# A state scan whose next unit's loads are spread over pairs, with v*B first in each TensorE step

## The edit

In `l0_scan` the next unit's v is loaded in a unit's first pair, and the four loads of S and dlt in its pairs 1, 2, 4 and 5, one each; S has a semaphore of its own. In TensorE's step v*B comes first, then the turn, if due, then one of the two column pieces of the sum over states. Turns move from steps 4, 7, 10 to 3, 7, 11. In `l0_steps` the running sum comes after dlt's last instruction and names x's PSUM place as the unused operand; so the wait for the sum moves from the logarithm (ScalarE) to the matmuls that make x (TensorE).

```diff
                     pe.wait_ge(s_s, i - 1)
+                    if i >= 4:
+                        pe.wait_ge(s_sum, i - 3)
...
                         act.wait_ge(s_dl, before(i - 1) + 1)
-                        if before(i - 1):
-                            act.wait_ge(s_sum, before(i - 1))
...
                     dve.wait_ge(s_q, i)
-                    if i >= 2:
-                        running_sum(i - 2, ln)
                     dve.wait_ge(s_s, i)
                     ds = dl[:, (i - 1) % ND, :]
                     dve.scalar_tensor_tensor(ds, ln, 0.0, ds, ALU.min, ALU.add).then_inc(s_dl, 1)
-            running_sum(U - 1, log(U - 1))
+                if i >= 2:
+                    running_sum(i - 2, ps[:, base(i):base(i) + SEG])
+            running_sum(U - 1, ps[:, base(U):base(U) + SEG])
...
-        TURN, EMPTY, STORE = (4, 7, 10), (LAG + 4, LAG + 7, LAG + 10), LAG + 5
+        TURN, EMPTY, STORE = (3, 7, 11), (LAG + 4, LAG + 8, LAG + 11), LAG + 5
...
-        NLOAD = 4
+        LOADS = (1, 2, 4, 5)
...
+            def load(u, part):
+                t, k, c0 = place(u)
+                x = part % 2
+                if u >= 2 and part == 0:
                     sp.wait_ge(s_scan, (u - 1) * N + 1)
-                for tile, name in ((S, "S"), (dlt, "dlt")):
-                    src = d[name][t * K + k].rearrange("(s p) c -> p s c", s=2)[:, :, c0:c0 + SEG]
-                    for x in range(2):
-                        sp.dma_start(tile[64 * x:64 * x + 64, i, :, :], src).then_inc(s_in[i], 16)
+                tile, name = ((S, "S"), (dlt, "dlt"))[part // 2]
+                src = d[name][t * K + k].rearrange("(s p) c -> p s c", s=2)[:, :, c0:c0 + SEG]
+                sp.dma_start(tile[64 * x:64 * x + 64, u % 2, :, :], src).then_inc((s_S, s_in)[part // 2][u % 2], 16)
...
-                if g == (0 if u == 0 else 1) and u + 1 < U:
-                    loads(u + 1)
+                if u + 1 < U:
+                    if g == 0:
+                        load_v(u + 1)
+                    if g in LOADS:
+                        load(u + 1, LOADS.index(g))
...
-            for j in range(J + LATE):
+            for j in range(J + LATE + 1):
                 u, n = divmod(j, N)
+                if j + 1 < J:
+                    v_b(j + 1)
                 if n in TURN and u + 1 < U:
                     turn(u + 1, TURN.index(n))
-                if j + 1 < J:
-                    v_b(j + 1)
-                if j >= LATE and (j - LATE) % 2:
-                    add_y((j - LATE) // 2)
+                p, odd = divmod(j - LATE - 1, 2)
+                if p >= 0:
+                    add_y(p, odd)
+                    if odd:
+                        add_so_far(p)
```

More of the change, by code:

```diff
@@ L605, in l0_scan @@
         s_in = [sem(f"in{i}") for i in range(2)]
+        s_S = [sem(f"S{i}") for i in range(2)]
         s_v = sem("v")
@@ L692, in _, with load_v @@
         def _(sp):
-            def loads(u):
+            def load_v(u):
                 t, k, c0 = place(u)
-                i = u % 2
                 if u:
@@ L699, in loads @@
                 sp.dma_start(v[:, :], d["v"][t * K + k, :, vc:vc + SEG]).then_inc(s_v, 16)
-                if u >= 2:
+            def load(u, part):
+                t, k, c0 = place(u)
+                x = part % 2
+                if u >= 2 and part == 0:
                     sp.wait_ge(s_scan, (u - 1) * N + 1)
-                for tile, name in ((S, "S"), (dlt, "dlt")):
-                    src = d[name][t * K + k].rearrange("(s p) c -> p s c", s=2)[:, :, c0:c0 + SEG]
-                    for x in range(2):
-                        sp.dma_start(tile[64 * x:64 * x + 64, i, :, :], src).then_inc(s_in[i], 16)
+                tile, name = ((S, "S"), (dlt, "dlt"))[part // 2]
+                src = d[name][t * K + k].rearrange("(s p) c -> p s c", s=2)[:, :, c0:c0 + SEG]
+                sp.dma_start(tile[64 * x:64 * x + 64, u % 2, :, :], src).then_inc((s_S, s_in)[part // 2][u % 2], 16)
             sp.dma_start(places[:, :, :], a["places"]).then_inc(s_places, 16)
-            loads(0)
+            load_v(0)
+            for part in range(4):
+                load(0, part)
             sp.dma_start(Ds[:, :, :], a["Ds"]).then_inc(s_ds, 16)
@@ L719, in _ @@
                                      ).then_inc(s_cb[p % NG], 16)
-                if g == (0 if u == 0 else 1) and u + 1 < U:
-                    loads(u + 1)
+                if u + 1 < U:
[3 more added lines that the diff above has]
+                        load(u + 1, LOADS.index(g))
             for i in range(2):
-                sp.wait_ge(s_in[i], 16 * NLOAD * U // 2)
+                sp.wait_ge(s_S[i], 32 * (U // 2))
+                sp.wait_ge(s_in[i], 32 * (U // 2))
             sp.wait_ge(s_v, 16 * U)
@@ L756, in turn, with add_y, add_so_far @@
                 mm.then_inc(s_turn, 1)
-            def add_y(p):
+            def add_y(p, piece):
                 u, g = divmod(p, G)
[L760 to L767, removed]
+                if piece == 0:
+                    if g == 0 and u:
+                        pe.wait_ge(s_evac, u)
+                    pe.wait_ge(s_hc, p + 1)
+                lo, hi = pieces(PY)[piece]
+                for s in range(2):
+                    mm = pe.matmul(ps[64 * s:64 * s + 64, lo:hi], places[:, 0, :], hc[:, p % NHP, s, lo - PY:hi - PY],
+                                   start=(g == 0), stop=(g == G - 1))
+                if piece:
+                    mm.then_inc(s_y, 1)
+            def add_so_far(p):
+                u, g = divmod(p, G)
                 if place(u)[1] and 2 <= g < 2 + len(y_pieces(u)):
@@ L878, in tanh @@
                 if n == 0:
-                    act.wait_ge(s_in[u % 2], (u // 2 + 1) * (16 * NLOAD))
+                    act.wait_ge(s_S[u % 2], 32 * (u // 2 + 1))
                 if j >= NR:
@@ L899, in _ @@
                 empty(0, part)
-            act.wait_ge(s_in[0], 16 * NLOAD)
+            act.wait_ge(s_in[0], 32)
             decay(0, own_part(0), s_own)
@@ L914, in _ @@
                         if (e + 1) % N == 0:
-                            act.wait_ge(s_in[(e + 1) // N % 2], ((e + 1) // N // 2 + 1) * (16 * NLOAD))
+                            act.wait_ge(s_in[(e + 1) // N % 2], 32 * ((e + 1) // N // 2 + 1))
                         decay(e + 1, own_part(e + 1), s_own)
```

## The computation

```python
dlt = softplus(einsum('bkrl,kdr->bkdl', dlt, dt_proj_w) + dt_proj_b[None, :, :, None])
dA = dlt[..., None] * A_log[None, :, :, None, :]
phi = exp(-cumsum(dA, axis=3))
dbx = dlt[..., None] * swapaxes(b, 2, 3)[:, :, None] * xs[..., None]
h = phi * cumsum(dbx / (phi + 1e-12), axis=3)
y = einsum('bkdln,bknl->bkdl', h, c) + Ds[None, :, :, None]
# then the four directions are turned back and added
```

## Baseline

| | |
|---|---|
| median of 3 runs | 2953.14 us (2947.25 to 2956.69) |
| profiled execution | 2948.89 us, span 2947.0 us |
| mean granted TensorE clock | 0.908 of full speed |
| VectorE busy | 2387.3 us (81%) |
| TensorE matmul busy | 2192.8 us (74%) |
| ScalarE busy | 1630.6 us (55%) |
| GpSimd busy | 1553.1 us (53%) |
| window 230 to 346 us (end of `l0_steps`): VectorE busy, clock | 93.53 of 116 us, 0.64 |
| window 800 to 1300 us (scan): VectorE busy, clock | 447.60 of 500 us, 0.92 |
| window 1300 to 1985 us (scan): VectorE busy, clock | 620.58 of 685 us, 0.95 |

### Profiler output for the unedited kernel

One profiled execution on the slowest core, in us unless ns is written; L12 is line 12 of the kernel. 1 busy time (PEld: TensorE's weight loads), 2 busy tenths in 40 slices (PEclk: granted clock), 3 DMA queues, 4 the chain that ended last, 5 costly groups with the idle time before them and its releaser, 6 DMA issues. The chain is left out here.

```text
span 2947.0 us, 81072 instructions
## 1 busy us (share of the span) xinstructions
PE 2192.8 (74%) x35284; PEld 1281.5 (43%) x35284; DVE 2387.3 (81%) x1941; ACT 1630.6 (55%) x2709; POOL 1553.1 (53%) x653
## 2 busy tenths in 40 slices
PE   6765366676677767777777777778985999799579
PEld 3442244444444444444444444434442555355444
DVE  5659689899898989899989889986787777699720
ACT  1646478778777777777777777863230000363220
POOL 0225578779686868788787868764000000198000
PEclk9976599999898999999999999998997999899689
DMA  1166654636546455546364554525005453100360
GB/s 48 82 197 267 211 142 131 168 108 165 142 119 157 119 148 136 136 126 167 106 168 123 138 130 132 153 77 191 0 1 142 114 129 98 43 8 8 82 88 24
DMA packets 149634, 348.19 MB, mean 118 GB/s; under 512 B 47611, under 2 KB 56704, under 8 KB 144288
## 3 DMA queue, kind: packets, MB, share of 16 engines
q1 hardware_dynamic: 148192, 338.88, 42.4%
q10 hardware_dynamic: 1088, 4.13, 0.6%
HBM read 245.73 MB, written 57.29 MB: 103 GB/s over the span
## 5 line engine op out<-in xcount | busy, mean ns | idle before, releaser
L843 POOL TENSOR_TENSOR l0c_hc<-l0c_cb,l0c_h 128x1536 f32<-128x1536 f32 x288 | 996.3, 3459 | 383.7 <-DVE l0c_h L814 374.3
L743 PE MATMUL ps<-l0c_img,l0c_vT 64*64 64x64 f32 x27648 | 576.4, 229 | 460.9 <-DVE l0c_r L796 393.5
L873 ACT ACTIVATE ps<-l0c_dlt,l0b_na 128x512 f32<-128x512 f32 (+1 forms) x1152 | 637.6, 577 | 370.1 <-DVE l0c_h L814 366.2
L743 PEld LDWEIGHTS ps<-l0c_img,l0c_vT 64*64 64x64 f32 x27648 | 501.8, 141 | 634.9 <-issue 590.1
L814 DVE TENSOR_TENSOR_SCAN l0c_h<-ps,l0c_last,l0c_r 128x768 f32<-128x768 f32 x384 | 696.7, 1814 | 2.9 <-ACT ps L873 1.9
L796 DVE SCALAR_TENSOR_TENSOR l0c_r<-l0c_r,ps 128x768 f32<-128x768 f32 x576 | 540.7, 939 | 149.7 <-PE ps L743 141.2
L882 ACT ACTIVATE l0c_r<-l0c_S,l0c_floor,l0b_na 128x768 f32<-128x768 f32 x576 | 585.6, 1017 | 0.0
L765 PE MATMUL ps<-l0c_hc,l0c_places 128*64 128x256 f32 (+1 forms) x2304 | 494.7, 553 | 6.8 <-POOL l0c_hc L843 3.4
L814 DVE TENSOR_TENSOR_SCAN l0c_h<-ps,l0c_r 128x768 f32<-128x768 f32 x192 | 336.2, 1751 | 0.7 <-issue 0.4
L1549 PE MATMUL ps<-l_prod,l_wa 128*96 128x384 f32 (+1 forms) x888 | 291.9, 492 | 25.5 <-DVE l_prod L1466 25.5
L830 POOL TENSOR_TENSOR l0c_img<-l0b_BC,l0c_places 128x768 f32<-128x768 f32 x192 | 283.3, 1478 | 7.7 <-DMA l0c_places<-in_places 7.7
(11 more groups left out here) (272 smaller groups left out, 2157.8 us busy)
## 6 DMA issues: line engine op xcount, KB each, us to landing
l0c_cb<-cf SPq DMA_DIRECT2D x768, 192.0 KB, 3.9
l0c_S<-S SPq DMA_DIRECT2D x72, 384.0 KB, 5.6
l0c_dlt<-dlt SPq DMA_DIRECT2D x72, 384.0 KB, 7.8
l_other<-l_p SPq DMA_DIRECT2D x22, 864.0 KB, 6.0
dlt<-l0s_dl SPq DMA_DIRECT2D x36, 384.0 KB, 2.3
v<-l0s_vv SPq DMA_DIRECT2D x36, 384.0 KB, 2.3
S<-l0s_So SPq DMA_DIRECT2D x36, 384.0 KB, 3.0
l0c_v<-v SPq DMA_DIRECT2D x36, 384.0 KB, 4.6
```

The source lines that it names most:

```text
L743: mm = pe.matmul(ps[64 * x:64 * x + 64, o:o + 64], vT[rows, u % 2, c, 64 * s:64 * s + 64], img[rows, q % NI, x, c, :], start=True, stop=True)
L843: pool.tensor_tensor(hc[:, p % NHP, :, :], rows, h[:, p % NH, :, :], ALU.mult).then_inc(s_hc, 1)
L873: act.activation(da[e % 2][:, part], dlt[:, u % 2, s, part], ACT.Exp, scale=na[:, 0, column(e)]).then_inc(done, 1)
```

## Forecast, written ahead of the run

The prediction took VectorE to set the pace in the state scan, with 141 us of its idling due to late v*B. It expected 100 us back and 15 us lost: 2953 - 100 + 15 = 2868 us, range 2830 to 2930.

## On the chip

Faster: a run takes 3.1% less time than it did.

The changed kernel takes 2860.74 us (median of 4 runs, 2857.44 to 2866.32) against 2952.27 us: a ratio of 0.9692, 95% interval 0.9669 to 0.9716, or 91.5 us less. The profiled execution has a span of 2855.6 us, and the granted TensorE clock rises from 0.908 to 0.925 of full speed.

The account below looks back on a forecast made before the run.

Parts of the forecast that it names:

- VectorE sets the pace, and its idle time is all that can be won.: State scan: VectorE's multiply and scan repeat every 2.57 us, floor 1480 of about 1637 us; 141.2 us of idling awaits v*B.
- Fetch queued behind the burst.: State scan: TensorE's unexplained stalls, 58.0 us in 35, taken for instruction fetch queued behind 1.5 MB of S and dlt loads.
- Spreading should take away most of the stalls.: State scan: loads cut to 384 KB per pair should remove most of the 58.0 us of TensorE stalls.
- Half clock as a consequence of the stalls.: State scan: after a stall TensorE runs at half clock, the sum taking 2.68 instead of 1.51 us; much of this should go.
- The forecast's example: State scan: VectorE's 2.27 us of idling, blamed on the sum over states at half clock after a 2.1 us stall.
- The sum of these parts.: State scan: stalls, half clock and late v*B make up 141 us of VectorE's waits, of which 100 us should come back.
- The even step made v*B late.: TensorE's scan step: v*B, whole sum (1.5 us) and often addition (1.1 us) or turn exceed 2.57 us, delaying the next v*B.
- Where turn and addition meet: TensorE's scan step: a loss of 5 us for odd steps holding both a turn and an addition of earlier sums.
- x waiting for the running sum.: Step stage: x waits for the running sum, bringing its loop close to VectorE's 4.43 us per unit; 10 us of loss.
- The way to the other side: Loads and C rows fill queues in every pair, stalls spread, x's wait costs 0.6 us in 36 units: 2975 us; slower 0.10.

## Looking back

### Why the prediction was right, and where it was not

The main cause: the kernel before loaded 1.5 MB in one burst per unit, and TensorE's instruction fetch waited behind it. With the four loads put back into one burst and all else as changed, the kernel takes 2944.74 us instead of 2860.74, 84 of the 91.5 us gained, and the scan stage 80 us more; with the bytes of the burst cut to 16 of 768 columns in the old kernel, it takes 2868.04 us, and the stalls of TensorE ahead of v*B's matmuls go from 58.0 to 2.9 us.

- **VectorE sets the pace, and its idle time is all that can be won.** Right. Its multiply and scan kept their durations (0.93 and 1.75 to 1.81 us), and the scan stage became 97.8 us shorter, as its waits for v*B fell from 141.2 to 46.5 us. The forecast had 100 us of the 141 come back; 94.7 did.
- **Fetch queued behind the burst.** Right, and now shown: all 117 stalls of 0.5 us or more in five kernels end 1.21 to 1.74 us behind the end of a packet of TensorE's instruction queue, whose packets start every 6.4 us. In the kernel before, the packets that ended a stall came after 3 us in which the DMA engines were busy for a share of 1.00, the others after a share of 0.46. The trace has that queue with 245 packets and 4.01 MB in the scan stage, 16.4 KB for each. The Trainium skill describes this refill (Runtime: NRT & Kernel Launch, section Instruction fetch mechanics): an engine's instructions come in blocks of 16 KiB, 256 instructions, through a DMA queue of its own. The trace agrees with the size. The section calls the cost "mostly hidden"; in this trace it was hidden for most packets, but behind 33 of the 245 TensorE had stood still for 60.1 us in all.
- **Spreading should take away most of the stalls.** This is the step that failed, in its size: the stalls were halved, 58.0 to 28.7 us, not mostly removed. The changed order of the TensorE step is part of that: with the loads spread and the old step, 11.1 us of stalls were left, and with a burst the new step has 91.0 us where the old one had 58.0. The forecast took the stalls to depend on the loads alone.
- **Half clock as a consequence of the stalls.** Half right. By the trace's record of the granted clock, TensorE was at half of full speed for 219.9 us of the scan stage before and for 95.6 us after. With the bytes of the burst cut in the old kernel it was 105.9 us, with the burst put back into the changed one 202.6 us. So about half of it came with the burst and its stalls, and some 100 us is there without them. What it cost depended on the order of the step as well, which the forecast left out. VectorE's waits of over 0.15 us were sorted by the wait itself and the 4.5 us before it: a stall of TensorE of 0.5 us or more, else half clock, else neither. Behind stalls VectorE waited 71.2 us before and 32.4 after, at half clock alone 51.4 and 7.8, of 148.8 and 57.5 us in all. At half clock alone it was 27.0 us with the bytes cut and the old step, but only 16.1 us with the burst and the new step, although the clock was low for nearly twice as long; the room that the new step leaves for slow matmuls would explain it. The forecast's example was misread: the wait of 2.27 us began at 1039.68 us, within the stall of 1038.63 to 1040.71 us, and ended at 1041.95 us, when the slow sum had run for 0.18 us. It belongs to the stall.
- **The sum of these parts.** Near, in part by luck. The forecast expected most of the stalls' part and much of half clock's; the waits behind stalls shrank by 38.8 of 71.2 us, those at half clock alone by 43.6 of 51.4 us. One gave less than expected and the other more.
- **The even step made v*B late.** Right, and small beside the loads: the old step put back alone costs 19 us by the medians (2879.32 us) and 10.5 us by the scan stage in the trace, as VectorE again waits for v*B, 60.0 us instead of 46.5. v*B and half a sum fit a step, 0.93 us and 0.65 or 1.08 us by turns, where the forecast had 0.75 for each.
- **Where turn and addition meet** in one TensorE step. Forecast 5 us, measured 9.6 us: 15 waits of 0.5 to 1.1 us, in 27 units with additions.
- **x waiting for the running sum.** Forecast a loss of 10 us; with the step stage put back alone the kernel takes 2851.73 us, 9 us less. The scan's first multiply comes at 342.4 us then, at 351.6 us in the whole change and at 343.2 us before.
- **The way to the other side** had the queues full in every pair, so that the stalls spread and don't shrink. They were halved, while the DMA share of the stage hardly changed (0.52 before, 0.54 after): it is not the mean load of the queues that holds the instructions up, but how full they are just ahead of a packet.

Undone one at a time, the parts are 84 us for the spread loads and 19 us for the step, less 9 us for x's wait: 94 us, where 91.5 were measured. So close a sum is partly chance, as the kernel before itself took 2952.27 us beside the changed kernel and 2957.77 us beside the runs with single parts undone. The lengths of the scan stage in the traces are the safer measure: spreading the loads is worth 80 us with the new step and 87 us with the old one, the new step 10 us with spread loads and 18 us with the burst.

### What to carry to other kernels

A stop in the middle of a run of matmuls that waits on nothing can be the engine's own instructions arriving late: look for a packet of the instruction queue that ends shortly before each restart (here 1.21 to 1.74 us), and for full DMA engines ahead of it. Where TensorE uses up thousands of small matmuls, a large load that isn't urgent is better issued in pieces between the small ones that are, since its bytes hold up the program as well as the data. Moving a wait from one engine to another is to be priced in the loop that it closes: here it cost 9 us that the rest of the change hid.

### What the runs showed that was not expected

TensorE's stalls ahead of v*B depend on its own order of work: with v*B first and the sum in two pieces they were 28.7 us against 11.1 with spread loads, and 91.0 against 58.0 with the burst, although both orders issue the same matmuls. The reason was not tried.

A stall costs more than its own length: with the bytes of the burst cut in the old kernel, 57.7 us of stalls went (60.1 to 2.4 us, all of TensorE's of 0.5 us or more), and the scan stage became 93.1 us shorter (1638.9 to 1545.8 us). With the stalls went 114 us at half clock.
